# Cross attention's products on 128 rows, the missing ones filled with zeros

## The edit

Scores, shifted scores and values read 128 rows instead of 73, 77 or 8, and the shifted products take 128 weight columns instead of 77. One side of each product has zeros in the added rows: the upper halves of Q and K are cleared at the start, the head rows and maxima get full-height tiles that are cleared, the context rows behind the 77th are cleared, and the column of ones ends at row 77. The two rows of ones in K that self attention uses are overwritten with zeros for cross attention.

```diff
-        c_mask = nc.dram_tensor("c_mask", [B, G * SK], BF16).ap()
+        c_mask = nc.dram_tensor("c_mask", [MASK_ROWS, B, G * SK], BF16).ap()   # MASK_ROWS = 3
...
-        head_rows = crest[0:2 * G, 0:G * SK // 2].bitcast(BF16).rearrange("p (g k) -> p g k", g=G)
-        max_rows = [t[0:2 * G, 0:S // 2].bitcast(BF16) for t in (mask_diff, ctxz)]
+        head_rows = crest[:, 0:G * P // 2].bitcast(BF16).rearrange("p (g k) -> p g k", g=G)
+        max_rows = [t[:, 0:S // 2].bitcast(BF16) for t in (mask_diff, ctxz)]
...
# SyncE
-                    sp.dma_start(K[MASK_ROW:MASK_ROW + 1, k, 0:G * SK], c_mask[batch - B:batch - B + 1, :] if isinstance(batch, int)
-                                 else c_mask[bass.ds(batch - B, 1), :]).then_inc(qk_in[k], 16)
+                    sp.dma_start(K[MASK_ROW:MASK_ROW + MASK_ROWS, k, 0:G * SK], c_mask[:, batch - B, :]).then_inc(qk_in[k], 16)
...
+                            sp.dma_start(c_mask[1:MASK_ROWS].rearrange("r b n -> (r b) n").unsqueeze(0), const_rows[0:1, 0:1, 0:G * SK].to_broadcast(
+                                [1, (MASK_ROWS - 1) * B, G * SK])).then_inc(c_stored, 16)
...
# TensorE: scores
-                        last = nc.tensor.matmul(bank[:, g * SK:(g + 1) * SK], Q[0:ROWS + 1, u.k, g, c * P:(c + 1) * P],
-                                                K[0:ROWS + 1, u.k, g * SK:(g + 1) * SK], start=True, stop=True)
+                        last = nc.tensor.matmul(bank[:, g * SK:(g + 1) * SK], Q[:, u.k, g, c * P:(c + 1) * P],
+                                                K[:, u.k, g * SK:(g + 1) * SK], start=True, stop=True)
...
# TensorE: shifted
-                    nc.tensor.matmul(bank[0:SK, :], K[0:ROWS + 1, u.k, c * SK:(c + 1) * SK],
-                                     Q[0:ROWS + 1, u.k, c, :], start=True, stop=False)
-                    last = nc.tensor.matmul(bank[0:SK, :], head_rows[:, c, :], max_rows[u.off % 2][:, :], start=False, stop=True)
+                    nc.tensor.matmul(bank[:, :], K[:, u.k, c * SK:c * SK + P],
+                                     Q[:, u.k, c, :], start=True, stop=False)
+                    last = nc.tensor.matmul(bank[:, :], head_rows[:, c, :], max_rows[u.off % 2][:, :], start=False, stop=True)
...
# TensorE: values
-                    last = nc.tensor.matmul(ov[n * VW:(n + 1) * VW, :], v_unit[0:SK, u.k, n, :],
-                                            probs[0:SK, u.off % 2, n * S:(n + 1) * S], start=True, stop=True)
+                    last = nc.tensor.matmul(ov[n * VW:(n + 1) * VW, :], v_unit[:, u.k, n, :],
+                                            probs[:, u.off % 2, n * S:(n + 1) * S], start=True, stop=True)
...
# VectorE, its first work
+            for t in (Q[P // 2:P, :, :, :].rearrange("p k g t -> p (k g t)"), K[P // 2:P, :, :].rearrange("p k t -> p (k t)")):
+                nc.vector.memset(t.bitcast(F32), 0.0).then_inc(consts, 1)
...
# GpSimd, at the start
+            pool.memset(ctx_sb[:, :, :], 0.0).then_inc(ctx_zeroed, 1)
+            pool.memset(key_rows[:, :], 1.0).then_inc(ctx_zeroed, 1)
+            pool.wait_ge(ctx_zeroed, 2)
+            pool.affine_select(out=key_rows[:, :], in_=key_rows[:, :], compare_op=ALU.is_ge, fill=0.0, base=SK - 1,
+                               pattern=[[0, 1]], channel_multiplier=-1).then_inc(ctx_zeroed, 1)
...
# GpSimd, the values of a cross unit
-                    pool.tensor_copy(v_unit[0:SK, u.k, :, 0:HD],
-                                     ctx_sb[0:SK, batch - B, u.k * G * HD:(u.k + 1) * G * HD].rearrange(
+                    if isinstance(u.it, int) and u.it == B:
+                        pool.tensor_copy(v_unit[:, u.k, :, HD:HD + 1], key_rows[:, :].unsqueeze(1).to_broadcast([P, G, 1]))
+                    pool.tensor_copy(v_unit[:, u.k, :, 0:HD],
+                                     ctx_sb[:, batch - B, u.k * G * HD:(u.k + 1) * G * HD].rearrange(
                                          "p (g d) -> p g d", g=G)).then_inc(vu_ready, 1)
...
# GpSimd, ahead of the cross units
-            pool.memset(head_rows[:, :, :], 0.0).then_inc(const_0, 1)
+            for t in (crest, mask_diff, ctxz):
+                pool.memset(t[:, 0:S // 2], 0.0).then_inc(const_0, 1)
...
-                                   pattern=[[-1, G], [0, SK]], channel_multiplier=1).then_inc((const_0, heads_set)[a], 1)
+                                   pattern=[[-1, G], [0, P]], channel_multiplier=1).then_inc((const_0, heads_set)[a], 1)
```

More of the change, by code:

```diff
@@ L33 @@
 ALL_ROWS = ROWS + 3
+MASK_ROWS = 3
 VW = 32
@@ L202, in decoder @@
         ctx_sb = sb("ctx_sb", [P, B, D])
+        key_rows = sb("key_rows", [P, 1])
         mask_sb = sb("mask_sb", [P, B * SK], I32)
@@ L354, in decoder @@
         heads_set = sem("heads_set")
+        ctx_zeroed = sem("ctx_zeroed")
         table_s, tiles_known = sem("table_s"), sem("tiles_known")
@@ L370, in decoder @@
         N_LOAD = 7
-        N_CONSTS = 9
+        N_CONSTS = 11
         X_STORE = PARTS * 16
@@ L447, in units @@
                         if k == 3:
-                            sp.dma_start(c_mask.rearrange("b (g k) -> g b k", g=G), mask_bias[0:G, :].rearrange(
+                            sp.dma_start(c_mask[0].rearrange("b (g k) -> g b k", g=G), mask_bias[0:G, :].rearrange(
                                 "g (b k) -> g b k", b=B)).then_inc(c_stored, 16)
+                            sp.dma_start(c_mask[1:MASK_ROWS].rearrange("r b n -> (r b) n").unsqueeze(0), const_rows[0:1, 0:1, 0:G * SK].to_broadcast(
+                                [1, (MASK_ROWS - 1) * B, G * SK])).then_inc(c_stored, 16)
             sp.wait_ge(q_stored[0], PARTS * 16)
@@ L458, in _ @@
             units(3)
-            sp.wait_ge(c_stored, (PARTS * PARTS + 1) * 16)
+            sp.wait_ge(c_stored, (PARTS * PARTS + 2) * 16)
             for it in (B, B + 1):
@@ L828, in _ @@
             act.wait_ge(qk_in[1], 2 * 16)
+            act.wait_ge(ctx_zeroed, 3)
             for to, of in ((x_all[:, :, :].rearrange("p b (i d) -> p b i d", d=D), x.rearrange("b (i p) d -> p b i d", p=P)),
@@ L908, in slot @@
                         if maxed.cross:
-                            nc.scalar.copy(max_rows[maxed.off % 2], mT_rows).then_inc(mT_out, 1)
+                            nc.scalar.copy(max_rows[maxed.off % 2][0:2 * G, :], mT_rows).then_inc(mT_out, 1)
                         else:
@@ L1429, in unit_values @@
                     pool.wait_ge(loaded, 16 * N_LOAD)
+                    pool.wait_ge(ctx_zeroed, 3)
                 wait(pool, pv_done, u.count(1, 1 - BODY))
                 if u.cross:
-                    pool.tensor_copy(v_unit[0:SK, u.k, :, 0:HD],
-                                     ctx_sb[0:SK, batch - B, u.k * G * HD:(u.k + 1) * G * HD].rearrange(
+                    if isinstance(u.it, int) and u.it == B:
+                        pool.tensor_copy(v_unit[:, u.k, :, HD:HD + 1], key_rows[:, :].unsqueeze(1).to_broadcast([P, G, 1]))
+                    pool.tensor_copy(v_unit[:, u.k, :, 0:HD],
+                                     ctx_sb[:, batch - B, u.k * G * HD:(u.k + 1) * G * HD].rearrange(
                                          "p (g d) -> p g d", g=G)).then_inc(vu_ready, 1)
@@ L1534, in _ @@
             pool.wait_ge(ctx_ready, 1)
-            pool.memset(head_rows[:, :, :], 0.0).then_inc(const_0, 1)
+            for t in (crest, mask_diff, ctxz):
+                pool.memset(t[:, 0:S // 2], 0.0).then_inc(const_0, 1)
             for a in range(2):
-                pool.wait_ge(const_0, 10 + a)
+                pool.wait_ge(const_0, 12 + a)
                 pool.affine_select(out=head_rows[:, :, :], in_=head_rows[:, :, :], compare_op=ALU.not_equal, fill=1.0, base=-a * G,
-                                   pattern=[[-1, G], [0, SK]], channel_multiplier=1).then_inc((const_0, heads_set)[a], 1)
+                                   pattern=[[-1, G], [0, P]], channel_multiplier=1).then_inc((const_0, heads_set)[a], 1)
             for it in (B, B + 1):
```

## The program it belongs to

```python
def _L0_xattn_ref(query, key, values, mask, W_out):
    N, Q, _ = query.shape          # 4, 512
    K = key.shape[1]               # 77
    q = query.reshape(N, Q, 16, 8)
    k = key.reshape(N, K, 16, 8)
    v = values.reshape(N, K, 16, 8)
    energy = jnp.einsum('nqhd,nkhd->nhqk', q, k)
    energy = jnp.where(mask == 0, jnp.float32(-1e+20), energy)
    attn = jax.nn.softmax(energy / jnp.sqrt(jnp.float32(128)), axis=-1)
    out = jnp.einsum('nhqk,nkhd->nqhd', attn, v).reshape(N, Q, 128)
    return out @ W_out.T
...
x = _layernorm(x + _L0_attn_ref(x, wq, wk, wv, wo), axis=-1)
x = _layernorm(x + _L0_xattn_ref(x, ctx_1024, ctx_1024, mask, W_out), axis=-1)
x = _layernorm(x + _L0_ffn_ref(x, gate_w, Wg, Wu, Wd, Sg, Su, Sd), axis=-1)
```

## The kernel as it stood

| what | before |
|---|---|
| median of 3 runs (lowest to highest) | 532.04 us (526.72 to 536.55) |
| the profiled execution's own time | 530.33 us |
| its span in the trace | 528.5 us |
| mean granted clock of TensorE | 0.775 |
| TensorE matmuls busy | 451.5 us, 85% |
| VectorE busy | 277.6 us, 53% |
| ScalarE busy | 255.2 us, 48% |
| GpSimd busy | 183.1 us, 35% |

### One profiled run, no edit

How to read it: one execution, slowest core, us unless ns; L and a number is a source line. 1 busy time by engine, 2 the same in 40 slices (tenths; PEclk the granted TensorE clock), 3 DMA queues, 4 the chain that set the end, 5 groups by cost and what they waited for, 6 DMA issues and landing times.

```text
span 528.5 us, 10129 instructions
## 1 busy us (share of the span) xinstructions
PE 451.5 (85%) x2924; PEld 246.8 (47%) x2940; DVE 277.6 (53%) x808; ACT 255.2 (48%) x510; POOL 183.1 (35%) x288
## 2 busy tenths in 40 slices
PE   4488999969998998999999999999787799999700
PEld 1323444524454453345454554444445587887600
DVE  2376888896778775235333444531466243443243
ACT  1012767746666756555335435344361365655404
POOL 2723446551333324111003053061065044444434
PEclk9656999988999997586555555555589799999955
DMA  5541134211211210254321021010011222221142
GB/s 175 188 142 60 60 124 166 90 35 43 90 36 50 65 27 28 67 152 115 77 51 27 26 88 31 26 40 0 2 41 40 57 63 61 64 60 50 35 164 80
DMA packets 35217, 36.91 MB, mean 70 GB/s; under 512 B 9457, under 2 KB 29057, under 8 KB 35057
## 3 DMA queue, kind: packets, MB, share of 16 engines
q1 hardware_dynamic: 25324, 24.17, 15.5%
q10 hardware_dynamic: 7589, 7.65, 5.0%
q0 software_dynamic: 2272, 4.69, 2.7%
HBM read 24.56 MB, written 11.77 MB: 69 GB/s over the span
## 4 chain that ended last, share of the span: by engine, by line
PE 65%; DVE 11%; issue 6%; POOL 5%; DMA 5%; ACT 4%; another core or an unknown queue 1%; SPq 1%; ACTq 0%; POOLq 0%; DVEq 0%
PE ov L595 7%; PE st L570 6%; PE sc L539 6%; PE st L575 5%; DVE neg_max L1242 5%; PE mT L777 5%; PE st L568 5%; PE ov L588 4%; PE oT L605 4%; PE sc L762 4%; PE st L762 3%; PE sc L533 3%; POOL x_sorted L1489 3%; PE tb L624 2%; ACT probs L879 2%
## 5 line engine op out<-in xcount | busy, mean ns | idle before, releaser
L1242 DVE TENSOR_REDUCE neg_max<-sc 128x1 f32<-128x384 f32 (+4 forms) x240 | 136.5, 595 | 94.4 <-PE sc L533 54.3
L879 ACT ACTIVATE probs<-st 128x512 f32<-128x512 f32 (+1 forms) x176 | 94.0, 560 | 70.8 <-PE st L575 68.5
L539 PE MATMUL sc<-K,Q 72*128 72x128 bf16 (+3 forms) x256 | 69.8, 326 | 18.7 <-DVE neg_max L1242 9.7
L1445 POOL TENSOR_SCALAR_AFFINE_SELECT probs<-probs 128x512 f32<-128x512 f32 x64 | 40.6, 635 | 98.5 <-ACT probs L879 97.0
L575 PE MATMUL st<-Q,K 75*128 75x512 bf16 (+3 forms) x256 | 68.3, 321 | 5.1 <-ACT probs L879 3.1
L874 ACT ACTIVATE probs<-st 77x512 f32<-77x512 f32 x64 | 37.6, 592 | 60.3 <-PE st L570 60.0
L1553 POOL DMA_INDIRECT y_pairs<-probs,t_at x39 | 37.3, 957 | 58.9 <-ACT probs L992 57.7
L539 PEld LDWEIGHTS sc<-K,Q 72*128 72x128 bf16 x256 | 21.5, 100 | 64.2 <-DVE neg_max L1242 46.1
L595 PE MATMUL ov<-probs,v_unit 128*32 128x128 f32 (+3 forms) x512 | 48.3, 474 | 0.4 <-POOL probs L1445 0.4
L1489 POOL DMA_INDIRECT x_sorted<-early,pair_row x32 | 31.6, 987 | 45.1 <-issue 25.9
L542 PE MATMUL sc<-causal,ident_bf 128*128 128x128 bf16 (+1 forms) x161 | 40.2, 250 | 0.0
(11 more groups left out here) (231 smaller groups left out, 740.5 us busy)
## 6 DMA issues: line engine op xcount, KB each, us to landing
Q<-q_rows SPq DMA_DIRECT2D x32, 288.0 KB
early<-x_sorted SPq DMA_DIRECT2D x39, 65.0 KB, 1.8
probs<-y_pairs SPq DMA_DIRECT2D x8, 256.0 KB, 5.8
q_rows<-xparts SPq DMA_DIRECT2D x12, 128.0 KB, 2.1
early<-in_w_gate ACTq DMA_DIRECT2D x2, 748.0 KB, 5.5
early<-in_w_up ACTq DMA_DIRECT2D x2, 748.0 KB, 4.5
k_rows<-parts SPq DMA_DIRECT2D x3, 384.0 KB, 2.9
K<-k_rows SPq DMA_DIRECT2D x16, 72.0 KB
```

Of the source, the lines that this page charges most:

```text
L539: nc.tensor.matmul(bank[:, n * w:(n + 1) * w], Q[0:ROWS, u.k, g, i * P:(i + 1) * P], K[0:ROWS, u.k, 0:w], start=(n == 0), stop=False, skip ...
L879: nc.scalar.activation(probs[:, u.off % 2, a:a + w], bank[:, 0:w], ACT.Exp, scale=float(HD) ** -0.5).then_inc(p_ready, 1)
L1242: nc.vector.tensor_reduce(to, of, AX_X, ALU.max, negate=True).then_inc(s_used, 1)
```

## Measured

New time over old: 0.917, so faster.

The kernel takes 486.34 us (median of 4 runs, 483.31 to 486.62) against 531.09 us for the kernel before (4 runs): a ratio of 0.917, 95% interval 0.9096 to 0.9243. All ratios here compare only executions in the faster of two states that the same kernel shows; of the kernel before these were two of seven beside the first four experiments and four of seven beside the last two. The profiled execution has a span of 484.8 us and a mean clock of 0.887, where it was 528.5 us and 0.775.

What follows compares the result with a forecast made beforehand. TensorE alone was taken to bound cross attention, at a clock of 0.50 for about 132 us. 532 - 48 for the higher clock + 3 for the clearing = 487 us, range 474 to 520.

Steps and rivals of the forecast that it cites:

- the filled rows: Cross attention: filling the array's rows lifts the clock from 0.50 to the upper level for most of 132 us.
- One reading of the forecast: Cross attention: scores, shifted scores and values read 73, 77 or 8 rows; only L605's small transposes fill 128 x 128.
- The time of a unit: Cross attention: TensorE's 15 us become 7.5; with VectorE's 6.96 and bank hand-overs, 9.5 for 15, saving 48 us.
- At the same clock the change would give nothing: Cross attention products: the change fills rows but removes no streaming column, so without a higher clock it gains nothing.
- The longer weight loads: Cross attention: weight loads growing from 77 to 128 columns hide behind matmuls.
- The clearing: Before the first products: one-time clearing of half of Q and K on VectorE, 3 us on the path.
- That TensorE would wait for other engines, and the clock fall back: Cross attention: clock falls back whenever TensorE waits for ScalarE and VectorE; not faster, about 536 us.
- the hand-overs of the PSUM banks: Cross attention: hand-overs between banks will show, so 9.5 us was put for 15 though TensorE's work becomes 7.5.

Runs made afterwards that it cites:

- the first four experiments: Changed kernel with 77 weight columns, 489.0 us; old rows, median 525.09; old rows but head product on 128, 488.11 to 496.98 and 1929.41; only head product on 8, 500.98.
- the last two: Changed kernel with old rows in scores, first shifted product and values, head product on 73 rows: 497.33 us, ratio 0.9521; on 40 rows: 510.77 us, ratio 0.976.

## Review

### Why the prediction was right in its time, and where its steps missed

The forecast was 487 us, because rows filled with zeros would lift TensorE's clock in cross attention; 486.34 was measured. **The main cause is as forecast: the filled rows.** With all rows filled but only 77 weight columns the kernel took 489.0 us; with 128 columns but the old row counts it took 515 to 538 us, no settled difference from the kernel before. Cross attention went from 169.5 to 122.8 us. Before, its clock was at 0.50, the 1.2 GHz level, for most of the stage, 0.57 in the mean; after, it is at 1.00, the 2.4 GHz level, for most of it, 0.92 in the mean. The Trainium skill, "TensorE: Matmul & The Clock Gate", section "What's actually happening", says that the throttled state is the default and that activity releases it. In the trace of the kernel before the clock stayed at 0.50 in stretches that matmul records, most of them on 73, 77 and 8 rows, filled for 15.00 of 15 us. One reading of the forecast was too narrow: not only the transposes at L605 filled 128 x 128 there, but also the products of a batch's projection and of its gate, at 3.8 us each from 260 to 345 us.

Point by point:

- **The time of a unit: 15 us of TensorE's work would become 9.5 at the new clock, and 48 us be saved.** Right in size: a unit went from 9.48 to 5.99 us, which is 9.5 for 15, and the stage is 46.7 us shorter. The parts were not as told: exposed weight loads, next, belong to the saving, and the waits of the last point cut into it.
- **At the same clock the change would give nothing.** Wrong: this step failed. At 0.50 a step of scores and shifted scores takes 1.11 us after and 1.40 before. The head product, the second shifted product that adds the maxima, read 8 rows, and its weights did not load under the matmul before it, nor those of the scores behind it under the head product; with 128 rows both load ahead. With the head product alone cut back to 8 rows, weight loading stood idle before each of its 64 loads, 17.5 us in all, and cross attention took 132.8 us, 10.0 more than in the changed kernel. How much of the 10.0 is the loads is not settled, as the mean clock was 0.87 there and 0.92 in the changed kernel; at 1.00 in both, a step took 0.78 and 0.58 us. The exposed loads alone are not what held the clock: with 40 rows in the head product, and 73 or 77 in the others, they stayed exposed and the clock was 0.98 from 240 to 260 us. The Trainium skill, "TensorE: Matmul & The Clock Gate", section "Step-by-step: what each phase is for", says that weight loads are pulled ahead of running matmuls when the row groups don't conflict or the load goes to the background buffer. The traces show where this case falls: beside products of 73 rows, all 64 loads of 8 or of 40 rows stood exposed, none of 73 rows and one of 128.
- **The longer weight loads, 77 to 128 columns, would hide.** They did not get longer: with all rows filled the median load of the first shifted product took 118 ns with 77 columns and 99 ns with 128.
- **The clearing would cost 3 us.** Too much, and no row gave that figure: the first scores of self attention start 0.74 us later (25.68 against 24.94).
- **Not foreseen: self attention, whose products are unchanged, took longer.** The first scores of cross attention came 6.85 us later, 0.74 of it from the start. Between transposes of the maxima, 2.9 us more came from 62 to 75 us and 2.7 from 166 us on, where its clock fell, as windows show (stretch, us, PE busy, clock, DMA share, GB/s), first of before and then of after:

```profile
66.00:74.00 8.00, 7.77 (x72) 1.00 0.21 74
...
170.00:180.00 10.00, 9.25 (x81) 1.00 0.14 38
```

```profile
66.00:74.00 8.00, 8.00 (x52) 0.68 0.10 34
...
170.00:180.00 10.00, 9.93 (x75) 0.82 0.11 37
```

  The clearing alone is not the cause: with the same clearing and the old row counts, cross attention began at 200.55 us. It began late, at 207.03 to 208.39 us, in all three traces of kernels with 128 rows in scores, first shifted product and values, and at 200.40 to 201.71 in the four others with the clearing, though those products run only later. What decides it stays open.
- **That TensorE would wait for other engines, and the clock fall back,** was named as the way to lose the gain. It happens, but seldom, and most of it not at the hand-overs of the PSUM banks, where it was looked for. GpSimd's eight scatters of a batch's rows, at 0.96 us with 0.30 between them, now stand ahead of the 1.05 us that the next batch's norm needs from it. The timeline of the kernel after:

```profile
291.62 0.96 POOL L1505 DMA_INDIRECT x_sorted<-early,pair_row  x1 [0.30 <-issue]
...
293.11 1.05 POOL L1468 TENSOR_TENSOR rstd<-var_eps,minus_half 128x4 f32<-128x4 f32 x1
294.26 1.11 DVE L1131 TENSOR_SCALAR x_new<-z,mean_var,rstd 128x128 f32<-128x128 f32 x4 [5.86 <-POOL rstd L1468]
...
295.43 1.12 PE L635 MATMUL tb<-ident,x_new 128*128 128x128 f32 x4 [5.59 <-DVE x_new L1131]
```

TensorE waits 5.59 us there, and its clock, by windows of the same kernel, is at the lower level behind it:

```profile
290.00:293.00 3.00, 0.00 (x0) 1.00 0.53 133
293.00:296.00 3.00, 0.57 (x3) 0.50 0.18 47
296.00:299.00 3.00, 3.00 (x22) 0.50 0.00 0
299.00:302.00 3.00, 3.00 (x30) 0.86 0.00 0
```

Over cross attention the waits for x_new, the rows behind the norm, are four and the largest of TensorE (us, times, longest); the hand-overs of the banks come behind them:

```profile
PE tb L635 <- DVE x_new L1131: 13.3, 4, 6.7
PE sc L537 <- DVE neg_max L1250: 4.3, 4, 1.5
```

The kernel before had the same scatters between slower units: in its cross attention no wait of TensorE was on x_new. The kernel without the scatters was not run, so what they cost is not measured.

So the time came out by terms that make up for each other: the clock and the hidden loads gave 46.7 us of cross attention, where the stalls took some back, 3.9 came off the end, and 6.9 were lost before cross attention. The cause and its size were forecast; that 487 and 486.34 lie less than 1 us apart is luck.

### What to carry to other kernels

In this kernel a stage in which TensorE was busy throughout, but at the lower clock, was not at its limit. Where a stage looks like that, see how many rows its products use, and try to fill them with zeros: at 0.50 a shifted product of 512 columns took 0.63 us with 73 rows and with 128, and for the clearing the first scores came 0.74 us later. Look for a product with very few rows between larger ones as well, because with 8 or 40 rows all 64 loads of one stood exposed. And when a stage becomes a quarter shorter, look at what an engine off the path does in it: GpSimd's scatters, on which nothing of TensorE waited before, stand ahead of its longest wait after.

### What was not expected of the hardware

- The head product is one of four kinds, and filling it alone gave 488.11 to 496.98 us in three executions of four, nearly the whole gain; the fourth, of 1929.41 us, is unexplained.
- The more rows of zeros, the more of the stage ran at the upper clock: with 8, 40, 73 and 128 rows in the head product and the old rows in the others, the mean clock of cross attention was 0.64, 0.72, 0.81 and 0.86, one execution each.
- A weight load of 128 columns is shorter than one of 77: 99 and 118 ns, medians of 64.
- The clock of unchanged self attention differs between kernels: 1.00 before and 0.68 after in the stretch from 66 to 74 us.
